# The tail of a gated two layer network: work by row block instead of by column block, and later gathers

### What is the reference?

```python
# per batch, layer 0's end: each row takes the sum of its 4 experts' output rows
x = x + g0 * sum(w[k] * expert_out[slot[k]] for k in range(4))
# layer 1
z = silu(layernorm(x))
x = x + tanh(gate1) * transpose(y_scan * z)      # y_scan was computed before
xn = layernorm(x)
mid = xn @ [lora_A | router_w]                    # 512 x (8*16 + 8)
share = top2(softmax(mid[:, 128:] + router_b))    # renormalised, times 2
y = xn @ base_w + base_b + (mid[:, :128] * share) @ lora_B
out = x + tanh(gate3) * y
```

### What does the change do?

ScalarE no longer normalises all four row blocks and then copies: from the third on it copies one finished bank after each normalisation. TensorE transposes the four column blocks of one row block into a bank, and starts a row block's low rank products once that block is copied. The transposed tile's layout changes with it. On GpSimd the gathers of batch 2 wait for the low rank products of batch 0, those of batch 3 for the products of batch 1; in both batches the last row block's gathers come after a bias addition.

```diff
-            def gather_slots(b):
-                for q in range(QT):
+            def gather_slots(b, qs):
+                for q in qs:
                     if b == 2 and q == 0:
-                        pool.wait_ge(combined, TOPK * QT)
+                        pool.wait_ge(mid_done, 1)
                     if b == 2 and q == QT - 1:
                         pool.wait_ge(yt_done, QT * (NB + 1))
                     if b == 3 and q == 0:
                         pool.wait_ge(combined, TOPK * QT * 2)
+                        pool.wait_ge(mid_done, 2)
...
-            gather_slots(0)
+            gather_slots(0, range(QT))
             pool.wait_ge(w_free, HS * STAGES + PRE_W)
-            gather_slots(1)
-            gather_slots(2)
-            add_bias(0)
-            gather_slots(3)
-            add_bias(1)
+            gather_slots(1, range(QT))
+            for b in (2, 3):
+                gather_slots(b, range(QT - 1))
+                add_bias(b - 2)
+                gather_slots(b, (QT - 1,))
             add_bias(2)
             add_bias(NB - 1)
...
                     rstd_root(2 * f + 1)
-                    norm(f, XN1[b % 2])
-                    norm_t(f, XNT1[b % 2], range(ET))
+                    act.wait_ge(zn_ready, 2 * f + 2)
+                    xn, xnt = XN1[b % 2], XNT1[b % 2]
+                    for q in range(QT):
+                        norm_one(f, xn, q)
+                        if q >= 2:
+                            norm_t(f, xnt, (q - 2,))
+                    norm_t(f, xnt, (2, 3))
...
+            def row_transposes(f, xn):
+                for q in range(QT):
+                    pe.wait_ge(xn_ready, QT * f + q + 1)
+                    if q >= 2:
+                        pe.wait_ge(xnt_ready, ET * f + q - 1)
+                    for k in range(ET):
+                        mm = nc.tensor.transpose(AUX[q % 2][:, k * P:(k + 1) * P], xn[:, q, k * P:(k + 1) * P], ID[:, :])
+                    mm.then_inc(xnt_done, 1)
...
-                    nc.tensor.matmul(PS[:, q], xnt[:, k, q * P:(q + 1) * P], BW[:, k, :], start=(k == 0),
+                    nc.tensor.matmul(PS[:, q], xnt[:, q, k * P:(k + 1) * P], BW[:, k, :], start=(k == 0),
...
-                    norm_transposes(f, XN1[b % 2], range(ET))
-                    pe.wait_ge(xnt_ready, ET * (f + 1))
+                    row_transposes(f, XN1[b % 2])
                     for q in range(QT):
+                        pe.wait_ge(xnt_ready, ET * f + q + 1)
                         for k in range(ET):
-                            mm = nc.tensor.matmul(MIDL[q // 2][:, q % 2, :], xnt[:, k, q * P:(q + 1) * P], LA[:, k, :],
+                            mm = nc.tensor.matmul(MIDL[q // 2][:, q % 2, :], xnt[:, q, k * P:(k + 1) * P], LA[:, k, :],
                                                   start=(k == 0), stop=(k == ET - 1))
                     mm.then_inc(mid_done, 1)
```

More of the change, by code:

```diff
@@ L640, in norm, with norm_one @@
                 for q in range(QT):
-                    nc.scalar.activation(xn[:, q, :], X[:, (f % NB) * QT + q, :], ACT.Identity, bias=NBI[:, q:q + 1],
-                                         scale=RS[:, q:q + 1]).then_inc(xn_ready, 1)
+                    norm_one(f, xn, q)
+            def norm_one(f, xn, q):
+                nc.scalar.activation(xn[:, q, :], X[:, (f % NB) * QT + q, :], ACT.Identity, bias=NBI[:, q:q + 1],
+                                     scale=RS[:, q:q + 1]).then_inc(xn_ready, 1)
             def rstd(v):
```

### What did one profiled run look like?

One profiled execution on the slowest core, in us unless ns is written; L12 is line 12 of the kernel. 1 busy time (PEld: TensorE's weight loads), 2 busy tenths in 40 slices (PEclk: granted clock), 3 DMA queues, 4 the chain that ended last, 5 costly groups with the idle time before them and its releaser, 6 DMA issues.

```text
span 1584.1 us, 13932 instructions
## 1 busy us (share of the span) xinstructions
PE 1260.0 (80%) x4244; PEld 701.9 (44%) x4244; DVE 1411.5 (89%) x1462; ACT 838.1 (53%) x1341; POOL 791.2 (50%) x413
## 2 busy tenths in 40 slices
PE   6786687898699768987869998899898898705887
PEld 2321232443244224443527565666565666503544
DVE  4899989989999999998997999999899999956883
ACT  5754827474775455434855765556554444412441
POOL 0465446445653553360564456555556565585511
PEclk8898999799999998998989999999999999956898
DMA  7355445534552553360466688676887788565401
GB/s 249 100 135 125 108 116 144 140 92 138 140 140 76 149 132 100 86 166 22 102 180 203 230 254 287 230 241 241 268 253 253 254 285 262 198 200 160 133 27 54
DMA packets 99834, 264.27 MB, mean 167 GB/s; under 512 B 10832, under 2 KB 11344, under 8 KB 93616
## 3 DMA queue, kind: packets, MB, share of 16 engines
q1 hardware_dynamic: 87936, 225.36, 48.7%
q0 software_dynamic: 11440, 37.50, 6.9%
q10 hardware_dynamic: 384, 0.52, 0.1%
HBM read 233.73 MB, written 29.62 MB: 166 GB/s over the span
## 4 chain that ended last, share of the span: by engine, by line
DVE 39%; PE 30%; issue 8%; DMA 5%; POOL 3%; ACT 1%; another core or an unknown queue 1%; DVEq 0%; SPq 0%; ACTq 0%; POOLq 0%
DVE state L1590 17%; DVE banks L1582 11%; PE banks L1088 8%; PE banks L1008 4%; PE banks L1099 3%; DMA expert_w<-in_moe_w 3%; PE banks L1236 3%; DMA ys_d<-expert_out 2%; DVE y_scan L1601 2%; PE banks L1055 2%; PE banks L1047 1%; PE banks L961 1%; POOL state L448 1%; PE banks L1266 1%; PE banks L1067 1%
## 5 line engine op out<-in xcount | busy, mean ns | idle before, releaser
L448 POOL TENSOR_TENSOR state<-state,bc_rows 128x1024 f32<-128x1024 f32 x256 | 606.1, 2369 | 665.7 <-DVE banks L1582 665.5
L1008 PE MATMUL banks<-state,ident 128*128 128x512 f32 x640 | 337.8, 659 | 132.9 <-POOL state L448 132.8
L1590 DVE TENSOR_TENSOR_SCAN state<-decay,banks 128x1024 f32<-128x1024 f32 x176 | 402.1, 2285 | 17.9 <-PE banks L1008 13.4
L1582 DVE TENSOR_TENSOR banks<-du,bc_rows 128x1024 f32<-128x1024 f32 x256 | 315.3, 1231 | 13.2 <-issue 0.5
L1088 PE MATMUL banks<-z_gate,expert_w 128*128 128x256 f32 (+1 forms) x1504 | 285.6, 348 | 8.4 <-DMA expert_w<-in_moe_w 7.6
L668 ACT ACTIVATE decay<-delta,neg_a 128x511 f32<-128x511 f32 x352 | 231.4, 712 | 95.0 <-DVE state L1590 86.7
L1088 PEld LDWEIGHTS banks<-z_gate,expert_w 128*128 128x128 f32 x1504 | 250.4, 191 | 61.4 <-issue 21.9
L1008 PEld LDWEIGHTS banks<-state,ident 128*128 128x128 f32 x640 | 120.1, 202 | 324.3 <-POOL state L448 212.5
L1590 DVE TENSOR_TENSOR_SCAN state<-expert_w,banks 128x1024 f32<-128x1024 f32 x80 | 182.9, 2286 | 8.4 <-ACT expert_w L668 5.7
L1099 PE MATMUL banks<-expert_w,hidden 128*128 128x512 f32 x316 | 155.5, 607 | 2.9 <-DVE hidden L1611 2.9
L1601 DVE TENSOR_TENSOR y_scan<-y_scan,state 128x1024 f32<-128x1024 f32 x96 | 118.4, 1234 | 3.8 <-POOL state L448 3.7
(11 more groups left out here) (303 smaller groups left out, 1588.5 us busy)
## 6 DMA issues: line engine op xcount, KB each, us to landing
bc_rows<-bc_d SPq DMA_DIRECT2D x208, 512.0 KB, 5.1
expert_w<-in_moe_w SPq DMA_DIRECT2D x48, 1536.0 KB, 9.1
ys_d<-expert_out SPq DMA_DIRECT2D x32, 512.0 KB, 10.4
ctx_t<-in_ctxT SPq DMA_DIRECT2D x8, 512.0 KB, 6.7
x_res<-in_x SPq DMA_DIRECT2D x4, 1024.0 KB, 10.5
xn_d<-y_scan SPq DMA_DIRECT2D x4, 1024.0 KB, 7.4
ys_d<-expert_out SPq DMA_DIRECT2D x15, 256.0 KB, 9.2
out_x<-x_res SPq DMA_DIRECT2D x3, 1024.0 KB
```

Of the source, the lines that this page charges most:

```text
L448: nc.gpsimd.tensor_tensor(W[:, c % 4], W[:, c % 4], bcast2(BC[:, u, 1, :]), ALU.mult).then_inc(mulc_done, 1)
L1008: mm = nc.tensor.matmul(PS[:, m], ID[:, :], W[:, c % 4, m, :], start=False, stop=True, skip_group_check=True)
L1582: nc.vector.tensor_tensor(drive(s), DU[:, s % 2, 2 * h:2 * h + 2, :], bcast2(BC[:, u, 0, :]), ALU.mult).then_inc(mulb_done, 1)
L1590: nc.vector.tensor_tensor_scan(flat(W[:, c % 4]), flat(DAS[c % da_slots(s, i)]), flat(drive(s)), 0.0, ALU.mult, ALU.add).then_inc(scan_don ...
```

### How long did it take before?

| | |
|---|---|
| median time, 3 runs | 1591.24 us |
| profiled execution, its own time | 1585.88 us |
| its span | 1584.1 us |
| busy: PE, DVE, ACT, POOL | 1260.0, 1411.5, 838.1, 791.2 us |
| chain that ended last: DVE, PE, issue, DMA | 39%, 30%, 8%, 5% |
| tail | about 1436 us to the end, 148 us |
| granted clock (share of full) in 1436 to 1460, 1460 to 1494, 1494 to 1527, 1527 to 1562, 1562 to the end | 0.62, 0.85, 0.90, 0.85, 1.00 |

### What was expected?

It took TensorE's in-order path from each normalisation to the end of its products to bound all four tail passes; -10 - 3.9 + 11 us gave 2.9 us faster, 1588.3 us, range 1582.5 to 1594.5.

### Faster or slower?

About level: a run takes 0.32% less time than it did.

The kernel takes 1587.01 us (median of 22 runs, 1580.84 to 1595.23) where the kernel before takes 1592.38 us on the same chip (22 runs, 1586.21 to 1603.15): ratio 0.9968, 95% interval 0.9954 to 0.9981, so 0.32% or about 5 us faster.

The account below looks back on a forecast made before the run.

Parts of the forecast that it names:

- Row blocks save 2.5 us a pass, 10 us in four: Tail, normalisation to low rank products: products start about 5 us after the normalisation instead of 7.45 us, their 6.44 us unchanged.
- The hold wins 3.9 us in the first pass: First tail pass, normalisation to bias addition: without gathers beside it, 33.3 us falls to the second pass's 29.45 us.
- VectorE's 12.25 us wait: First tail pass: VectorE's wait during the transposes and products, which the hold was to relieve of gathers.
- The second pass, used as the undisturbed one: Tail, normalisation to bias addition: its 29.45 us served as measure for the first pass's 33.3 us.
- If the stall isn't made by the gathers, the 3.9 us stay: First tail pass: no hold gain; with 6.1 us lateness twice and 2 us saved a pass, about 1595.4 us; no separate chance.
- The last row block's combination comes 5.5 us late, twice, 11 us: VectorE, ahead of the next normalisation's bias: the combination waits for gathers behind the bias addition, for batches 2 and 3.
- The 6.1 us worked out from the trace before: Last row block's first combination: 12.0 us of bias, issue and landing after the bias addition's start, against 5.95 us before.
- the discount for an emptier queue: Landing of the last row block's gathers: an emptier queue perhaps cuts the combination's lateness from 6.1 to 5.5 us.

### Why was the prediction right, and where its terms were off?

The main cause of the outcome: the change shortens the path from a normalisation through the low rank products to the next addition of transposed y (in the last pass, to the end) by 18.0 us in four passes, mostly because the products start sooner. It lengthens the path from that addition to the next normalisation by 7.35 us in each of two passes, because VectorE waits there for the last row block's gathers (6.62 us idle ahead of a 0.75 us combination). What is left is 3.3 us in the pair of traces and 5.4 us in the medians (1592.38 to 1587.01).

The structure of the sum held, and both its sides were too small: 18.0 us won where 13.9 us were forecast, 14.7 us lost where 11 us were. The errors nearly cancelled, so that the time came out near the forecast is in good part luck.

- "Row blocks save 2.5 us a pass, 10 us in four": right. With the gathers as after the change, work by row block against work by column block is worth 2.7, 1.0, 5.4 and 2.8 us, 11.9 us in all. Of these, 2.7, 2.3, 2.9 and 2.5 us are products that start sooner: 4.9 us after the normalisation (5 us forecast, 7.45 us before). The rest is mostly their own time, which isn't fixed as the sum has it: the same 32 matmuls took 3.9 us at a granted clock of 1.00 and 6.4 us at 0.61. In the second pass they took 4.84 us by row block and 3.97 us by column block, in the third 3.87 and 6.32 us.
- "The hold wins 3.9 us in the first pass": the direction was right, the size mis-set, and the wait that it was read from was not the one that cost most. It took one pass of one trace as the measure of the other. With only the gathers' part of the change the first pass fell from 32.39 to 26.28 us, 6.1 us: 4.7 us because ScalarE's copies are no longer late and the products start 7.45 us after the normalisation instead of 12.19 us, and 1.4 us because they take 3.97 us instead of 5.37 us, at a granted clock of 1.00 instead of 0.73. VectorE's 12.25 us wait, which the prediction named, cost 0.1 us in that trace. A second trace of the unchanged kernel has 32.86 and 32.95 us in its first two passes, 6.6 and 6.7 us more than with the gathers held; 2.5 and 2.1 us of that are again the products' own time, and 4.1 and 4.6 us the late wake-ups. The second pass, used as the undisturbed one, was disturbed in one of two traces.
- "If the stall isn't made by the gathers, the 3.9 us stay": the gathers have their part in it. By row block and with the old gather order the first pass took 33.37 us, 9.8 us more than with the gathers held; with plain loads of fixed rows in place of batch 2's gathers it took 24.55 us, while the next pass of that execution, with gathers, took 32.86 us. But gathers beside a pass don't always stall it: in the run by row block with the old gather order the second pass took 24.11 us with 16 gathers beside it, less than the 25.31 us after the change. There VectorE came to the products 1.0 us after they had ended and had nothing to wait for; in the pass of 32.86 us it came 0.3 us before their end. So with work by row block the hold of batch 3's gathers takes away a stall of some executions and not of all.
- "The last row block's combination comes 5.5 us late, twice, 11 us": right in kind, mis-sized; it is 7.35 and 7.36 us. The 6.1 us worked out from the trace before were right and the discount for an emptier queue was not: the landing took 3.55 us, 0.16 us less than before, but from the start of the bias addition to the combination it was 12.0 us, as worked out. What the sum left out is that GpSimd reaches the bias addition late. Before, it began that 0.92 us after VectorE's first addition of transposed y, which after the change would be 1464.5; the 12 held gathers keep it busy until 1465.77. That is the other 1.26 us.
- That this price hangs on the order and not on the hold is shown twice. With the bias addition after all 16 gathers, the stretch from the addition of transposed y to the next normalisation is 12.3 us instead of 15.1 us and the kernel takes 0.9923 of before; with the combination moved behind the normalisation's bias it is 7.70 us and the kernel takes 0.9892 of before.
- Not counted, and small: the first combination of the next batch's second row block also waits for a held gather (2.61 us idle in the first pass), so the addition of transposed y comes 0.93 and 1.55 us after those transposes start in passes 1 and 2, against 0.64 us in pass 3.

### What carries over to other kernels?

Where an engine works in order, ask of every transfer that you delay which instruction first waits for it and what stands behind that instruction: here a 0.75 us combination held a whole pass for 7 us, and moving it behind the normalisation's bias and four additions was worth more than the change (1577.39 us in four runs, against 1587.01 us). Where late wake-ups like these show in a trace, try GpSimd's gathers beside stretches in which TensorE runs long without handing over (here the base products) instead of beside chains of short hand-overs, or let the waiting engine come after what it waits for. And measure a stall against more than one execution: the "undisturbed" pass of one trace was disturbed by 4.4 us in the next.

### What did the runs show of the hardware?

- **Late wake-ups beside gathers.** While GpSimd issued 128x512 gathers at a step of about 1.25 us, engines that waited for TensorE often woke late. In the first pass of three traces ScalarE's copies came after 2.27, 2.91, 2.96 and 5.03 us of idle time put down to "remote"; in the second passes they were on time with gathers beside them. VectorE's first step on the products came 1.95 to 9.8 us after their end in all six passes in which it waited for them beside gathers. Where it stalled fully (five of the six) it began 20.2 to 20.8 us after the normalisation, 3.4 to 4.5 us after the last gather of the batch was issued (for example 1455.89 and 1460.00 in the second trace of before), and no gather packet was still moving. In the sixth it was woken while gathers still ran, 1.95 us late. In the one pass in which gathers ran and VectorE came after the products' end (by 1.0 us), it didn't stall, and the pass took 24.11 us; where it came 0.3 us before their end it waited 10.11 us, and the pass took 32.86 us. What carries the delay isn't settled; it wasn't tried with fewer or slower gathers. The traces speak against instruction fetch: the DMA view of the kernel before from 1436 to 1460, where VectorE has been woken at 1459.40, has a single queue, the gathers' own:

```profile
## 3 DMA queue, kind: packets, MB, share of 16 engines
q0 software_dynamic: 1404, 4.57, 63.1%
```

  The Trainium skill (Runtime: NRT & Kernel Launch, Instruction fetch mechanics) says that each engine's sequencer fetches its instructions through a DMA queue of its own; the page of the profile shows such queues (q8, q14) over the whole span, and none is active in this window (the next packet, of q8, comes at 1460.4, 1 us after the wake-up). In the second pass of the run with plain loads, too, no instruction packet moved between 1482 and VectorE's start at 1501.63.
- **A combination beside a bias addition.** With GpSimd's bias addition running, VectorE's combination, whose gathered row and sum both lie in SBUF, took 2.33 us instead of 0.75 us, and ended 0.57 us after GpSimd. The additions of transposed y, which read one operand from PSUM, took 1.41 us for two beside a bias addition and without one. The Trainium skill (GPSIMD Engine Reference, Specifications) names this: "contention with DVE instructions in a 2-port perf mode or with two SBUF inputs". The trace of the run with the bias addition last agrees, for two SBUF inputs, with the 2.33 us.
- **The clock in the products.** In the run with plain loads the granted clock was 0.50 and 0.51 of 2.4 GHz from 1448 to 1456, after 12 us in which TensorE was busy for 1.5 us, and 1.00 from 1456 to 1460, in the middle of the 32 products, which took 5.0 us; where the higher clock was there from their start the same products took 3.9 us (after the change, 1.00 from 1444.8 to 1448.6).
